# A cross-attention block whose scores are computed in both orientations, in sets of four heads

## What was changed

Four heads (32 rows of q and k each, one row group each) form a set, and a step has four slots s, one per set. `scores` computes a set with matmuls of 32 rows, one per pair of halves, head and query tile, into four PSUM banks; nothing is stacked by DMA. VectorE takes all row maxima of the set in one instruction and splits them in two halves; TensorE transposes them, ScalarE copies them out, and `turned_scores` computes the scores again with keys on the partitions, adding the negated maxima by a matmul with ones. Their exponentials are the transposed probabilities at once. GpSimd adds the two key tiles, and a matmul with ones gives the denominators, already spread. ScalarE and VectorE form the reciprocal from a logarithm, an exponential and one correction. The high halves of `cT` and `xT` move from VectorE to ScalarE, the low half of `oT` to GpSimd; x for the residual has buffers of its own (`xr`); the projections are regrouped; the logits are formed as four partial sums on four column groups and added by one more matmul; these and the routing matmuls stand at the ends of the slots.

```diff
-        q_stack = sh.over("q_stack", 4 * two, [P, H, T], F32R)
-        k_stack = sh.over("k_stack", 5 * two, [P, H, T], F32R)
-        qk = sh.over("qk", 6 * two, [P, 4, HB, T])
+        qk = sh.over("qk", 4 * two, [P, 4, KC, T], F32R)
...
-        S = [ps("S0"), ps("S1")]
-        TP = [ps("TP0"), ps("TP1")]
+        S = st.enter_context(nc.psum_tensor("S", [P, HB, 512], F32))
...
-            def fill_stack(j, stack, first, parts, done, rows=range(4)):
-
-                for r in rows:
-                    sp.dma_start(stack[32 * r:32 * r + 32, 4 * j:4 * j + 4, :].bitcast(F32),
-                                 qk[32 * j:32 * j + 32, first + parts[r], :, :]).then_inc(done, 16)
...
+                for s in range(HB):
+                    bb, ss = before(b, s)
+                    if attn if s >= 1 else fin:
+                        after(pool, o_hi, HB * bb + ss + 1)
+                        nc.gpsimd.tensor_tensor(oT[:, 1, ss, :], o_n[:, ss % 2, :], oT[:, 0, ss, :],
+                                                ALU.subtract).then_inc(o_lo, 1)
+                    if attn:
+                        for a in range(EX):
+                            after(pool, expd, EX * (HB * b + s) + a + 1)
+                            after(pool, pv, HB * b + s)
+                            nc.gpsimd.tensor_tensor(pairs[:, 2 * a:2 * a + 2, :], pT[:, 2 * a:2 * a + 2, 0, :],
+                                                    pT[:, 2 * a:2 * a + 2, 1, :], ALU.add).then_inc(paired, 1)
...
-            def exps(b, s):
-                t = H * b + s
-                after(act, maxed, t + 1)
-                after(act, turned, t - 1)
-                if s % 8 == 0:
-                    after(act, rsum, 2 * b + s // 8 - 1)
-                for q in range(TT):
-                    last = nc.scalar.activation(pr[:, s % 2, q, :], S[s % 2][:, T * q:T * q + T], ACT.Exp,
-                                                bias=negmax[:, s % 2, q:q + 1],
-                                                accum_out=den[:, s // 8, s % 8, q:q + 1])
-                last.then_inc(expd, 1)
-
-            def take_pT(b, s):
-
-                after(act, turned, H * b + s + 1)
-                after(act, pv, 4 * b + s // 4)
-                copy(pT[:, s % 4, :, :].rearrange("p a t -> p (a t)"), TP[s % 2][:, :]).then_inc(pT_act, 1)
...
+                    if attn:
+                        after(act, max_mm, HB * b + s + 1)
+                        after(act, turned, HB * b + s)
+                        copy(mxT[:], S[:, 0, 0:T]).then_inc(max_out, 1)
...
+                    if attn if s >= 1 else fin:
+                        n = HB * bb + ss
+                        after(act, pv, n + 1)
+                        nc.scalar.activation(lnden[:], O[:, T:2 * T], ACT.Ln).then_inc(den_ln, 1)
+                        after(act, den_ln, n + 1)
+                        after(act, den_inv, n)
+                        nc.scalar.activation(guess[:], lnden[:], ACT.Exp, scale=-1.0).then_inc(den_guess, 1)
...
+                    if attn:
+                        after(act, turned, HB * b + s + 1)
+                        after(act, pv, HB * b + s)
+                        for a in range(EX):
+                            after(act, paired, EX * (HB * b + s - 1) + a + 1)
+                            nc.scalar.activation(pT[:, 2 * a:2 * a + 2, :, :].rearrange("p h c t -> p (h c t)"),
+                                                 S[:, 2 * a:2 * a + 2, :].rearrange("p h n -> p (h n)"),
+                                                 ACT.Exp).then_inc(expd, 1)
...
-            def invert(b, jp):
-                after(dve, expd, H * b + 8 * jp + 8)
-                nc.vector.reciprocal(rs[:], den[:, jp, :, :]).then_inc(rsum, 1)
-                after(dve, rsum, 2 * b + jp + 1)
-                after(dve, rden_mm, 2 * b + jp)
-                nc.vector.tensor_copy(rden[:].rearrange("p q h d -> p h q d"),
-                                      rs[:].unsqueeze(3).broadcast_to([P, H // 2, TT, DK])).then_inc(rden_out, 1)
...
+            def take_max(n):
+                by_tile = mx[:].rearrange("p q (c j) -> p c q j", c=HB)
+                after(dve, score, n + 1)
+                nc.vector.reduce_max(rawmax[:], S[:].rearrange("p c (q t) -> p c q t", q=TT), axis=AX.X,
+                                     negate=True).then_inc(maxed, 1)
+                after(dve, maxed, n + 1)
+                after(dve, max_mm, n)
+                nc.vector.scalar_tensor_tensor(by_tile[:, :, :, 0].bitcast(F32R), rawmax[:], 1.0, rawmax[:], ALU.mult,
+                                               ALU.max).then_inc(max_hi, 1)
+                after(dve, max_hi, n + 1)
+                nc.vector.scalar_tensor_tensor(by_tile[:, :, :, 1].bitcast(F32R), rawmax[:], 1.0, by_tile[:, :, :, 0],
+                                               ALU.mult, ALU.subtract).then_inc(max_lo, 1)
+
+            def normalise(n, par):
+                after(dve, den_guess, n + 1)
+                nc.vector.tensor_tensor(close[:], O[:, T:2 * T], guess[:], ALU.mult).then_inc(den_close, 1)
+                after(dve, den_close, n + 1)
+                nc.vector.scalar_tensor_tensor(inverse[:], close[:], 2.0, guess[:], ALU.subtract,
+                                               ALU.mult).then_inc(den_inv, 1)
+                after(dve, den_inv, n + 1)
+                after(dve, o_lo, n - 1)
+                nc.vector.scalar_tensor_tensor(o_n[:, par, :], O[:, 0:T], -1.0, inverse[:], ALU.mult,
+                                               ALU.mult).then_inc(o_norm, 1)
 
...
+            def scores(n, s):
+                for qt in range(TT):
+                    for i, (hq, hk) in enumerate(HALVES):
+                        for c in range(HB):
+                            r = slice(32 * c, 32 * c + 32)
+                            last = mm(S[:, c, T * qt:T * qt + T], qk[r, hq, s, P * qt:P * qt + P],
+                                      qk[r, 2 + hk, s, :], start=(i == 0), stop=(i == 2),
+                                      skip_group_check=True)
+                last.then_inc(score, 1)
+
+            def turned_scores(n, s):
+                after(pe, max_out, n + 1)
+                for kt in range(TT):
+                    for i, (hk, hq) in enumerate(HALVES):
+                        for c in range(HB):
+                            r = slice(32 * c, 32 * c + 32)
+                            mm(S[:, c, T * kt:T * kt + T], qk[r, 2 + hk, s, P * kt:P * kt + P],
+                               qk[r, hq, s, :], start=(i == 0), stop=False, skip_group_check=True)
+                    for c in range(HB):
+                        r = slice(32 * c, 32 * c + 32)
+                        last = mm(S[:, c, T * kt:T * kt + T], ones_r[r, :], mxT[r, :], start=False, stop=True,
+                                  skip_group_check=True)
+                last.then_inc(turned, 1)
+
+            def weigh(n, s, par):
+                after(pe, expd, EX * (n + 1))
+                after(pe, o_norm, n)
+                for kt in range(TT):
+                    for c in range(HB):
+                        mm(O[32 * c:32 * c + 32, 0:T], v[:, par, kt, DK * (HB * s + c):DK * (HB * s + c) + DK],
+                           pT[:, c, kt, :], start=(kt == 0), stop=(kt == TT - 1), skip_group_check=True)
+                for c in range(HB):
+                    after(pe, paired, EX * n + c // 2 + 1)
+                    last = mm(O[32 * c:32 * c + 32, T:2 * T], ones_wide[:, 0:DK], pairs[:, c, :], start=True, stop=True,
+                              skip_group_check=True)
+                last.then_inc(pv, 1)
...
+                    if attn:
+                        after(pe, max_lo, n + 1)
                         for qt in range(TT):
...
-                            last = mm(S[s % 2][:, T * qt:T * qt + T], q_stack[:, s, P * qt:P * qt + P], k_stack[:, s, :],
-                                      start=True, stop=True)
-                        last.then_inc(score, 1)
-                    if attn if s >= 2 else fin:
-                        bb, hh = (b if s >= 2 else b - 1), (s - 2) % H
-                        after(pe, expd, H * bb + hh + 1)
-
-                        after(pe, pT_dve if hh % 2 else pT_act, 8 * bb + hh // 2)
-                        for kt in range(TT):
-                            for qt in range(TT):
-                                last = turn(TP[hh % 2][:, T * kt + P * qt:T * kt + P * qt + P],
...
+                        weigh(HB * bb + ss, ss, (k if s >= 1 else k - 1) % 2)
+                    if s == 1 and ahead:
+                        after(pe, cT_lo, 2 * (b + 2) + 1)
+                        turn_tiles(ct, 1, cT_mm)
+                    if s == 2 and ahead:
+                        after(pe, xT_lo, 2 * (b + 2) + 1)
+                        turn_tiles(xt, 1, xT_mm)
+                    if s == 3 and fin:
+                        after(pe, x2T_out, 2 * (b - 1) + 1)
```

(156 more changed lines are left out.)

513 lines of the change are left out of this document (206 added, 307 removed).

## The program it belongs to

```python
def _L0_xattn_ref(q, k, v, Wq, bq, Wk, bk, Wv, bv, Wo, bo):
    qh = split_heads(q @ Wq + bq)
    kh = split_heads(k @ Wk + bk)
    vh = split_heads(v @ Wv + bv)
    scores = jnp.einsum('bhqd,bhkd->bhqk', qh, kh) / jnp.sqrt(jnp.float32(dk))
    attn = jax.nn.softmax(scores, axis=-1)
    ctx = jnp.einsum('bhqk,bhkd->bhqd', attn, vh)
    ctx = ctx.transpose(0, 2, 1, 3).reshape(B, T, D_MODEL)
    return ctx @ Wo + bo

def _L0_ffn_ref(x, gate_w, gate_b, w1, w2):
    logits = jnp.einsum('bsd,ed->bse', x, gate_w) + gate_b
    probs = jax.nn.softmax(logits, axis=-2)
    vals_t, idx_t = jax.lax.top_k(probs.transpose(0, 2, 1), K)   # K = 8
    ...
    merged = jnp.einsum('bked,bke->bed', tok, vals)
    h = jax.nn.gelu(jnp.einsum('bei,eih->beh', [merged, 1], w1), approximate=False)
    o = jnp.einsum('bej,ejo->beo', [h, 1], w2)
    return the rows of o, weighted by vals, added into the picked tokens

x = x + jnp.tanh(g_xattn[0]) * _L0_xattn_ref(_layernorm(x), ctx, ctx, Wq, bq, ...)
x = x + jnp.tanh(g_ffn[0]) * _L0_ffn_ref(_layernorm(x), gate_w, gate_b, w1, w2)
```

## The kernel as it stood

| what | value |
|---|---|
| runs | 2235.27, 2235.71, 2241.09 us (median 2235.71) |
| the profiled execution | 2243.81 us, span 2242.2 us |
| TensorE matmul busy | 1913.0 us (85%) |
| TensorE weight load busy | 1351.2 us (60%) |
| VectorE busy | 1245.6 us (56%) |
| ScalarE busy | 973.7 us (43%) |
| GpSimd busy | 162.7 us (7%) |
| HBM read, written | 344.99 MB, 38.40 MB |

### One profiled run, no edit

One profiled execution on the slowest core, in us unless ns is written; L12 is line 12 of the kernel. 1 busy time (PEld: TensorE's weight loads), 2 busy tenths in 40 slices (PEclk: granted clock), 3 DMA queues, 4 the chain that ended last, 5 costly groups with the idle time before them and its releaser, 6 DMA issues. The chain is left out here.

```text
span 2242.2 us, 41232 instructions
## 1 busy us (share of the span) xinstructions
PE 1913.0 (85%) x13886; PEld 1351.2 (60%) x13886; DVE 1245.6 (56%) x2533; ACT 973.7 (43%) x3128; POOL 162.7 (7%) x203
## 2 busy tenths in 40 slices
PE   5999999999999999999999999977666666666665
PEld 4888888878887888887887888852211111121122
DVE  5778778877777777877877787751000000000034
ACT  3666666666566665666666666651000000000000
POOL 1001010010010001101001001100000000000000
PEclk8999999999999999999999999998888878888765
DMA  5565656565565555555555656678999999999999
GB/s 163 140 152 146 146 130 149 139 152 134 134 155 146 141 125 147 147 139 137 133 140 148 153 124 147 181 262 321 422 422 422 422 423 422 422 422 423 423 343 384
DMA packets 137355, 520.32 MB, mean 232 GB/s; under 512 B 25677, under 2 KB 26701, under 8 KB 104238
## 3 DMA queue, kind: packets, MB, share of 16 engines
q1 hardware_dynamic: 116358, 460.68, 64.1%
q0 software_dynamic: 12096, 40.38, 5.6%
q10 hardware_dynamic: 8704, 16.78, 1.9%
HBM read 344.99 MB, written 38.40 MB: 171 GB/s over the span
## 5 line engine op out<-in xcount | busy, mean ns | idle before, releaser
L457 ACT ACTIVATE pr<-S,negmax 128x256 f32<-128x256 f32 x1024 | 477.6, 473 | 513.6 <-DVE negmax L633 457.3
L633 DVE TENSOR_REDUCE negmax<-S 128x2 f32<-128x512 f32 x512 | 351.1, 686 | 200.4 <-PE S L765 199.1
L1053 PE MATMUL OP<-ring,hT 128*32 128x512 f32 x1024 | 179.4, 864 | 159.0 <-DMA ring<-L_ffn_w_in 155.8
L775 PE MATMUL TP<-ident,pr 128*128 128x128 f32 x2048 | 306.6, 272 | 0.2
L775 PEld LDWEIGHTS TP<-ident,pr 128*128 128x128 f32 x2048 | 235.8, 140 | 1.7 <-issue 1.7
L726 PE MATMUL A<-xT,w_q 128*128 128x256 f32 x1536 | 217.6, 291 | 6.3 <-issue 4.8
L765 PE MATMUL S<-k_stack,q_stack 128*128 128x256 f32 x1024 | 210.4, 287 | 11.3 <-issue 4.3
L726 PE MATMUL A<-cT,w_k 128*128 128x256 f32 x1536 | 214.4, 289 | 2.8 <-DVE cT L586 2.8
L978 ACT ACTIVATE o<-FP 32x512 f32<-32x512 f32 x32 | 18.8, 587 | 456.0 <-PE FP L1060 456.0
L1008 DVE COPY part<-OP 128x512 f32<-128x512 f32 x32 | 22.1, 692 | 347.3 <-PE OP L1056 347.3
L735 PE MATMUL A<-w_o,oT 128*128 128x512 f32 x768 | 209.5, 408 | 0.6 <-DVE oT L624 0.6
(11 more groups left out here) (126 smaller groups left out, 2353.3 us busy)
## 6 DMA issues: line engine op xcount, KB each, us to landing
ring<-L_ffn_w_in SPq DMA_DIRECT2D x256, 1024.0 KB, 26.3
q_stack<-qk SPq DMA_DIRECT2D x512, 128.0 KB, 2.3
k_stack<-qk SPq DMA_DIRECT2D x512, 128.0 KB, 2.4
xt<-x_in SPq DMA_DIRECT2D x32, 512.0 KB, 3.7
ct<-ctx_in SPq DMA_DIRECT2D x32, 512.0 KB, 3.8
x<-x_in POOLq DMA_DIRECT2D x32, 512.0 KB, 5.2
y_out<-x POOLq DMA_DIRECT2D x32, 512.0 KB, 3.2
xr<-y_out SPq DMA_DIRECT2D x16, 1024.0 KB, 23.3
```

Source lines behind the costliest of these rows:

```text
L457: last = nc.scalar.activation(pr[:, s % 2, q, :], S[s % 2][:, T * q:T * q + T], ACT.Exp, bias=negmax[:, s % 2, q:q + 1], accum_out=den[:, ...
L633: nc.vector.reduce_max(negmax[:, s % 2, :], S[s % 2][:, :].rearrange("p (q t) -> p q t", q=TT), axis=AX.X, negate=True).then_inc(maxed, 1)
L775: last = turn(TP[hh % 2][:, T * kt + P * qt:T * kt + P * qt + P], pr[:, hh % 2, qt, P * kt:P * kt + P], ident[:])
L1053: last = mm(OP[n][B * c:B * c + B, :], hT[:, n, s, B * c:B * c + B], ring[:, PER * n + KC + c, D * s:D * s + D], start=(s == 0), stop=(s = ...
```

## On the chip

New time over old: 1.0164, so slower.

The kernel went from 2238.4 us to 2277.94 us (medians of four runs each), a ratio of 1.0164 with a 95% interval of 1.0142 to 1.0185: slower by 1.6%.

A forecast was written before the change was run, and what follows sets the result against it. TensorE was taken to bound the attention stage. Per batch, 17.2 us removed less 11.1 us added saves 6.1 us, less 1 us for the chain; 5 us x 32 = 160 us gives 2080 us, range 1980 to 2480 us.

The forecast's parts named there:

- TensorE bounds the stage: Attention stage before the change: TensorE busy 584.08 of 600 us at full clock, so a batch costs what TensorE does.
- 17.2 us per batch are removed: TensorE, attention stage: 64 probability transposes 9.5 us, 32 stacked score matmuls 6.5 us, 8 transposes spreading reciprocals 1.2 us.
- forecast saving of 6.1 us: TensorE, per batch: 17.2 us removed less 11.1 us added, before 1 us is given back for the chain.
- matmuls of 32 rows run four at a time: Both score computations: 96 + 128 matmuls of 32 rows, four row groups side by side, cost 7.8 us per batch.
- The way to slower that was named: 32-row weight loads follow one another, 0.125 us each, 28 us instead of 7.8; some 2680 us; slower overall 0.37.
- transposes of maxima and denominators cost 3.3 us: Added on TensorE per batch: 8 transposes of maxima, 1.2 us, and 16 denominator matmuls in two records each, 2.1 us.
- the chain costs only 1 us per batch: One set of score banks: scores to exponentials take 9 to 10 us per set, near TensorE's need; 1 us given back.

## Review

### Why the prediction was wrong

The forecast was 2080 us (range 1980 to 2480 us, slower given a chance of 0.37); measured were 2277.94 us, 1.6% slower than before.

The main cause: TensorE sets the pace of the attention stage of the kernel before, and the change put as much work on it as it took off. Counting from the start of each group of its matmuls to the start of the next, 11.9 us per batch went and 12.5 us came: 128 + 96 matmuls of 32 rows cost 8.9 us, the transposes of the maxima 1.4 us, the denominators 2.2 us. So most batches that route nothing have one and the same length (an undisturbed step): 44.2 us before, 44.3 us after. Beside it there is now a second limit almost as close, the dependency chain of each set of four heads through the one set of score banks: scores, maxima, their transposes, second scores, exponentials. In the changed kernel, with 32 of the 144 projection matmuls of a batch left out the time fell by 42 us, with the maxima taken over half the keys by 28 us, with both by 83 us.

- *That TensorE bounds the stage* agrees with what added work costs in the kernel before: with each transpose of probabilities made twice it took 187 us more, with each stacked score matmul made twice 97 us more. No run took these matmuls away and left the rest as it was.
- *That 17.2 us per batch are removed* is the step that failed. It divided the busy time of a group by its count: 0.150 us for a transpose, 0.204 us for a stacked score matmul. Such a duration holds the tail of each burst, under which the next group is already at work. From start to start they cost 0.112 and 0.123 us, and adding one more costs 0.098 and 0.100 us in an undisturbed step. The whole was 11.9 us, not 17.2 us. Of the 6.7 us between the forecast saving of 6.1 us and the 0.6 us more that were measured, 5.3 us come from here and 1.4 us from what was added. The Trainium skill (Perfetto Trace Analysis, "Identifying the Most-Contended Engine") says that matmul busy time is not a good measure of how close TensorE is to its limit, as its instructions are pipelined; the trace agrees: TensorE was busy for 584 of 600 us before and 578 after, less, while the mean step grew by 0.5 us.
- *That matmuls of 32 rows run four at a time* was right, and their price nearly so: 8.9 us per batch against 7.8. With all of them on one row group (heads 1 to 3 left out, head 0 computed four times) the kernel took 3338 us. The way to slower that was named, weight loads one after another at 0.125 us each and some 2680 us, did not come true: a load of 32 rows is recorded with 183 ns, about as long as the 191 ns of one of 128 rows, but 2088 of them cover only 74.5 us, 0.036 us each. The kernel is slower, but not for the reason named. The Trainium skill (TensorE: Matmul & The Clock Gate, "Measured speedup vs the span model") gives 3.07 times the speed for four tiles of 32 rows and 512 columns; here, at 256 columns, starts are 0.045 and 0.034 us apart on four row groups and 0.131 and 0.128 us on one, 2.9 and 3.8 times as much (0.123 us where the granted clock was 1.00).
- *That transposes of maxima and denominators cost 3.3 us* came out within 0.3 us, at 3.6 us, in part by luck: some 0.75 us of it is TensorE waiting for the maxima, not transposing.
- *That the chain costs only 1 us per batch* failed too, if less. It was put at 9 to 10 us per set of heads. With 32 of the projections' matmuls left out, TensorE had 4.2 us less to do per batch, yet undisturbed steps only fell from 44.3 to 42.7 us, 10.7 us per set, and the kernel to 2235.5 us; TensorE's wait for the maxima rose from 16.4 to 44.5 us in 1000 us. So most of a saving on TensorE would have been held back. That this also holds for the full 6.1 us is likely by this run, but no run shows it.
- *Routing and the ends* were not in the sum, and most of the loss lies there. Of 30.8 us between the profiled executions, 7.6 us lie before batch 1 begins, 8.4 us in the seven batches of 1 to 30 that route a group of four, 4.1 us in the 23 others, and 11.6 us in the last batch; the experts behind it are 0.9 us shorter. The batches that route answer to neither cut (351.0 us for the seven in the changed kernel, 349.3 us with both). TensorE waits 2.2 us in each for ScalarE to copy out the transposed picks, a wait that the matmuls of the kernel before do not have; that this is what makes them longer is read from the trace.
- In the first batch the output projection does not yet stand beside the chain, and in the last one the projections of q and k are gone, so the chain's length shows. The granted clock has a part in it too, which no run separates. Stretches of the kernel before (batch 0; the first 12 heads of the last batch), the clock third from the right:

```profile
59.60:96.60 37.00, 35.08 (x276) 30.83 (x277) 28.04 (x53) 24.45 (x85) 0.00 (x0) 0.96 0.61 146
1463.00:1485.00 22.00, 19.76 (x153) 15.11 (x154) 16.58 (x31) 15.58 (x54) 1.48 (x2) 1.00 0.74 237
```

and of the kernel after (batch 0; the first three sets of the last batch):

```profile
61.90:104.20 42.30, 37.28 (x445) 30.21 (x444) 23.98 (x43) 19.50 (x37) 12.09 (x11) 0.92 0.12 39
1483.00:1516.00 33.00, 24.57 (x296) 17.18 (x296) 18.37 (x32) 12.60 (x25) 11.89 (x12) 0.90 0.98 388
```

With the same matmuls as the changed kernel in another order, batch 0 ran at a granted clock of 1.00 and took 40.3 us, not 42.3.

In the last batch the starts of sets lie 9.5, 11.2 and 11.9 us apart, where four heads took 5.7, 9.8 and 6.4 us before: 10.7 of the 11.6 us. One such set of the changed kernel, from the timeline of all engines:

```profile
1492.63 1.65 PE L698 MATMUL S<-qk 32*128 32x256 f32 x24 [2.14 <-ACT pT L508]
...
1494.34 2.29 DVE L566 TENSOR_REDUCE rawmax<-S 128x8 f32<-128x2048 f32 x1 [2.71 <-PE S L698]
1496.66 0.17 DVE L570 SCALAR_TENSOR_TENSOR mx<-rawmax 128x8 fp32r<-128x8 f32 x1
...
1497.94 0.38 PE L796 MATMUL S<-ident,mx 128*128 128x128 f32 x2
...
1498.36 0.38 ACT L402 ACTIVATE mxT<-S 128x256 fp32r<-128x256 f32 x1 [5.57 <-PE S L796]
...
1499.68 0.63 PE L709 MATMUL S<-qk 32*128 32x256 f32 x12
...
1500.96 1.94 ACT L508 ACTIVATE pT<-S 128x1024 f32<-128x1024 f32 x2 [0.30 <-PE S L713]
...
1503.82 0.78 PEld L698 LDWEIGHTS S<-qk 32*128 32x128 f32 x24 [0.37 <-issue]
1503.83 0.98 PE L698 MATMUL S<-qk 32*128 32x256 f32 x24
```

Each engine waits for the one before: 1.7 us until the scores are there, 2.7 us for the maxima, and so on, 11.2 us in all. The first of these is long because the granted clock was at its lower level from 1492.6 to 1496.1 us: the same 24 matmuls take 0.98 us at 1503.83 us. A single set of banks allows no second set meanwhile; before, two heads were always in work. That this chain makes the ends longer is read from the trace, not shown by a run: with the reduction 1.07 us shorter per set, the last batch's first three sets took 1.9 us less, not 3.2, and the rest 0.9 us more at a lower granted clock (0.68, not 0.73). What takes its place is open.

### What to carry to other kernels

- Price what leaves a pipelined TensorE by the distance from its first start to the next group's start, not by busy time over count: short bursts (two or four matmuls) are overpriced by a third to two thirds, long runs by about a tenth (0.140 us against 0.126 for a projection matmul of 256 columns), and a change that swaps the one for the other is then judged too kindly.
- Before counting on a saving on the bounding engine, add up the dependency chain that will be left. Here, of 4.2 us of TensorE's work left out of a batch, 1.6 us came back in an undisturbed step.
- Look apart at the first and the last turn of a software pipeline, where less covers the chain, and at turns with extra work. Here the common step has one length before and after, and 27.6 of 30.8 us lie in the ends and in every fourth step.

### What the runs showed of the hardware

- Matmuls of 32 rows on four row groups start 0.034 to 0.045 us apart, and it does not matter whether the four groups take turns or each gets three in a row: 2283.24 us against 2277.94 us. On one row group they start 0.13 us apart, and 0.123 us where the granted clock was 1.00. Loads of 32 rows in four row groups overlap as well: each is recorded with 183 ns, and 2088 cover 74.5 us, 0.036 us each. On one row group 1217 cover 154.8 us, 0.127 us each.
- With nearly no gap left on TensorE (599.66 of 600 us, 510.47 us of loads) and its 32-row matmuls on one row group, the granted clock was 0.78, between its two levels of 1.2 and 2.4 GHz as a mean, in place of 1.00. With the transposes made twice, 596.98 of 600 us busy, it stayed at 1.00. Which difference between the two kernels lowers it was not tried.
